# A mixture-of-experts kernel: the last four expert tiles added to their tokens on TensorE, gate weights sorted to the slots, the front reordered

**Profiler page.** One profiled execution on the slowest core, in us unless ns is written; L12 is line 12 of the kernel. 1 busy time (PEld: TensorE's weight loads), 2 busy tenths in 40 slices (PEclk: granted clock), 3 DMA queues, 4 the chain that ended last, 5 costly groups with the idle time before them and its releaser, 6 DMA issues.

```text
span 149.8 us, 2895 instructions
## 1 busy us (share of the span) xinstructions
PE 120.6 (81%) x814; PEld 95.7 (64%) x814; DVE 88.2 (59%) x297; ACT 64.7 (43%) x182; POOL 73.8 (49%) x86
## 2 busy tenths in 40 slices
PE   6997999899999999879764569999999999940000
PEld 2767489464585776669321469899999999940000
DVE  6697067642366999996885243776666665310063
ACT  1202104563362646368954125535555666630050
POOL 0151012500002558384966777777777777777100
PEclk9997589999999999999999857999999999996555
DMA  5999799800000000002020222212122232110253
GB/s 129 352 284 358 181 403 416 360 8 0 0 0 4 0 0 0 2 0 75 2 71 18 56 53 58 53 49 59 49 52 30 52 49 52 51 39 0 60 220 140
DMA packets 6687, 14.17 MB, mean 95 GB/s; under 512 B 1230, under 2 KB 3662, under 8 KB 6416
## 3 DMA queue, kind: packets, MB, share of 16 engines
q1 hardware_dynamic: 4192, 9.68, 18.3%
q0 software_dynamic: 1472, 2.59, 7.8%
q10 hardware_dynamic: 1008, 1.73, 3.8%
HBM read 11.88 MB, written 2.56 MB: 96 GB/s over the span
## 4 chain that ended last, share of the span: by engine, by line
PE 55%; DVE 14%; POOL 13%; issue 8%; DMA 6%; POOLq 1%; ACT 0%; SPq 0%; DVEq 0%
PE psum L534 51%; PE psum L537 4%; POOL row_hot L335 4%; POOL returned L359 3%; DMA late<-returned 3%; DMA xg<-table,fetch 2%; POOL xg L351 2%; POOL probs L323 2%; DVE small L971 2%; DMA returned<-y_out,dest 1%; DVE stats L848 1%; DVE shifted L978 1%; DVE small L983 1%; POOLq L58 1%; DVE small L987 1%
## 5 line engine op out<-in xcount | busy, mean ns | idle before, releaser
L515 ACT ACTIVATE hT<-psum,setup 128x128 f32<-128x128 f32 x92 | 26.2, 368 | 24.6 <-PE psum L534 24.6
L534 PE MATMUL psum<-xgT,w_now 128*128 128x128 f32 x184 | 26.1, 287 | 2.1 <-DVE xgT L1154 2.1
L359 POOL DMA_INDIRECT returned<-y_out,dest x23 | 23.4, 1019 | 7.0 <-issue 6.4
L351 POOL DMA_INDIRECT xg<-table,fetch x23 | 22.6, 984 | 8.5 <-issue 6.4
L534 PEld LDWEIGHTS psum<-xgT,w_now 128*128 128x128 f32 x184 | 23.7, 202 | 2.8 <-DVE xgT L1154 2.7
L534 PE MATMUL psum<-w,hT 128*128 x184 | 25.2, 282 | 0.0
L534 PEld LDWEIGHTS psum<-w,hT 128*128 128x128 f32 x184 | 23.2, 198 | 0.1
L302 POOL TENSOR_SCALAR var_eps<-rows 128x4 f32<-128x4 f32 x7 | 1.8, 255 | 37.3 <-DVE rows L851 37.3
L534 PE MATMUL psum<-zeros 128*128 128x512 f16 x53 | 16.2, 451 | 1.2 <-DVE zeros L868 1.2
L1158 DVE TENSOR_TENSOR y_out<-psum,b 128x128 f32<-128x128 f32 x23 | 6.7, 290 | 15.8 <-PE psum L534 15.8
L1142 DVE COPY w_now<-w 128x512 f32 x23 | 10.4, 450 | 5.0 <-PE psum L534 3.0
(11 more groups left out here) (157 smaller groups left out, 207.5 us busy)
## 6 DMA issues: line engine op xcount, KB each, us to landing
w<-in_w SPq DMA_DIRECT2D x2, 2048.0 KB, 10.6
table<-rows SPq DMA_DIRECT2D x2, 260.0 KB, 4.0
xT<-in_xT ACTq DMA_DIRECT2D x2, 256.0 KB, 5.2
late<-in_x SPq DMA_DIRECT2D x2, 256.0 KB, 4.9
gate_T<-in_gate_T ACTq DMA_DIRECT2D x1, 512.0 KB, 9.8
wq<-in_wq SPq DMA_DIRECT2D x1, 512.0 KB, 10.3
wo1T<-in_wo1T SPq DMA_DIRECT2D x1, 512.0 KB, 11.1
wo<-in_wo SPq DMA_DIRECT2D x1, 512.0 KB, 12.3
```

What stands on the lines that cost most here:

```text
L351: pool.indirect_dma_start(out=xg[:, j, :], out_offset=None, in_=table, in_offset=bass.IndirectOffsetOnAxis(ap=fetch[:, j:j + 1], axis=0)). ...
L359: pool.indirect_dma_start(out=returned, out_offset=bass.IndirectOffsetOnAxis(ap=dest[:, n:n + 1], axis=0), in_=y_out[:, n, :], in_offset=N ...
L515: nc.scalar.activation(hT[:, n % 3, c, :], bank((5, 7)[n % 2])[:, P * c:P * c + P], ACT.Gelu, bias=b1[:, bass.ds(which, 1), c]).then_inc(g ...
L534: return nc.tensor.matmul(o, lhsT, rhs, start=start, stop=stop, skip_group_check=True)
```

**Old kernel.**

| what | before |
|---|---|
| time, median of 3 runs | 150.81 us (149.23 to 153.76) |
| the profiled execution's own time | 151.64 us |
| span of the profiled execution | 149.8 us |
| TensorE (PE) busy | 120.6 us, 81% |
| VectorE (DVE) busy | 88.2 us, 59% |
| ScalarE (ACT) busy | 64.7 us, 43% |
| GpSimd (POOL) busy | 73.8 us, 49% |
| mean granted TensorE clock | 0.908 of full |

**Task.**

```python
x = x + attention(layernorm(x), ctx)          # one head, 32 keys
x = x + gated_cell(layernorm(x))              # two steps, sigmoid and tanh gates
x = x + attention16(layernorm(x), ctx)        # 16 heads of 64, with w_o and b_o
# mixture of experts on xf = layernorm(x): E = 8 experts, the best TOP_K = 2 of each token
gate = softmax(xf @ w_gate.T)
topk_scores, topk_idx = top_k(gate, 2)
cw = (one_hot(topk_idx, 8) * topk_scores[..., None]).sum(axis=1)
h = gelu(einsum('td,edh->teh', xf, W1) + b1)  # 128 -> 512
y = einsum('teh,ehd->ted', h, W2) + b2        # 512 -> 128
x = x + einsum('ted,te->td', y, cw)
```

**Change tried.** The last 4 of the 23 slots are no longer stored to DRAM. For each, VectorE compares the 1,024 token numbers with the token of each row (`mark_tokens`), and TensorE multiplies this one-hot matrix with the slot's output and sums into two PSUM banks that hold all 1,024 tokens (`give_back`). The sum is opened by the products of the gate weights with the second biases (`second_biases`), so `take_y` adds no bias. It multiplies by the gate weight of the row instead: the weights are split into three float16 pieces and sorted to the slots by one-hot products (`split_weights`, `mark_parts`, `shares`, `read_weights`), ahead of the first slots. `returned` is set to zero by a transfer first, since rows of the last four slots are no longer written. At the end the PSUM sums and the four pieces read back are added with no scaling. The load of b2 and two new transfers (`zeroed`, `token_in`) move behind earlier waits on SyncE's queue.

In the front, the products with `gate_T` (`const_psum`) and the biases made from them move behind the first attention stage, `gate_output` moves behind the first `turn_x`, and the numbers of zero products change.

```diff
@@ -30,15 +30,21 @@
 TOP = 2
 SLOTS = (TOP * B * S + E * (P - 1)) // P
 AHEAD = 12
+BY_TENSOR = 4
+BY_DMA = SLOTS - BY_TENSOR
+TOKENS_AT = (8, 10, 12, 14, 16, 17)[:BY_TENSOR]
+PIECES = 3
+UNIT = 32768.0
 ROW = D + 2
 WIDE = E + D
 SCORE_BANKS = (2, 3, 4, 0)
+SUM_BANKS = (3, 6)
 ATTEND_BANKS = (7, 1, 7, 1, 7, 1, 2, 3)
 NEVER = 3e38
 TINY = 1.2e-38
-WARM_UP, WARM_KEYS, WARM_COPY, WARM_FIRST = 10, 2, 6, 4
+WARM_UP, WARM_KEYS, WARM_COPY, WARM_FIRST, WARM_TURN, WARM_NORMAL = 10, 2, 6, 7, 1, 2
 WARM_CHOICE, WARM_PLACE, WARM_FETCH = 6, 10, 10
 ROWS_OF_ACT = {0: ((0, 0), (0, 1), (0, 2), (0, 3)), 1: ((0, 0), (0, 1))}
...
@@ -178,6 +185,15 @@
         g_small = sb("g_small", [P, 3, B, T])
         weigh = sb("weigh", [P, B, TOP, T, E])
         weight = sb("weight", [P, B, TOP, T])
+        both = sb("both", [P, B, T, E])
+        bothT = sb("bothT", [B * T * E, P])
+        part = sb("part", [P, PIECES, B * TOP * T])
+        piece = sb("piece", [P, PIECES, B * TOP * T], F16)
+        part_hot = sb("part_hot", [P, B * TOP * T, PIECES, SLOTS], F16)
+        row_weight = sb("row_weight", [P, SLOTS])
+        second = sb("second", [P, BY_TENSOR])
+        token_of = sb("token_of", [P, BY_TENSOR])
+        nothing = sb("nothing", [P, 2 * D])
         xg = sb("xg", [P, SLOTS, ROW])
         xgT = sb("xgT", [D, 3, P])
         w1_now = sb("w1_now", [D, 3, F])
@@ -188,6 +204,8 @@
         late, gates, keep_c, new_c, c1x2, c2x2, hT0 = overlay("late", [
             [D, 2, 3, S], [D, S], [D, S], [D, S], [D, S], [D, B, S]], [P, 24, 256])
+        b2 = wo1T[0:B * T * E].rearrange("d c p -> d (c p)")
+        token_hot = late[:, 8:8 + 4 * BY_TENSOR].rearrange("p (l c) n -> p l (c n)", l=BY_TENSOR)
         squared = hT0.rearrange("p b (t d) -> p b t d", d=D)
         x0 = hT0.rearrange("p b (t d) -> p b t d", d=D)
         back = late[:, 0:TOP * B * T * D // 256].rearrange("p a n -> p (a n)").rearrange(
...
@@ -265,13 +286,19 @@
             sp.wait_ge(wo1_in, 16)
             sp.dma_start(w1[:, :, :], i["w1"]).then_inc(w1_in, 16)
             sp.dma_start(w2[:, :, :, :], i["w2"]).then_inc(w2_in, 16)
-            sp.dma_start(b2[:, :, :], i["b2"].partition_broadcast(P)).then_inc(b2_in, 16)
+            sp.wait_ge(gate_ready, 1)
+            sp.dma_start(b2, i["b2"]).then_inc(b2_in, 16)
+            sp.wait_ge(nothing_ready, 1)
+            sp.dma_start(returned.rearrange("(p a i) d -> p a (i d)", p=P, i=2),
+                         nothing[:, :].unsqueeze(1).to_broadcast([P, TOP * B * T // 2, 2 * D])).then_inc(zeroed, 16)
+            sp.wait_ge(x2_ready, B)
+            sp.dma_start(token, i["token"].partition_broadcast(P)).then_inc(token_in, 16)
             for b in range(B):
                 sp.wait_ge(rstd_ready, B * 3 + b + 1)
                 sp.dma_start(table[S * b:S * b + S, :].rearrange("(p i) d -> p i d", i=T),
                              rows[:, b, :, E:E + ROW]).then_inc(table_in_dram, 16)
-            sp.wait_ge(y_sent, 16 * SLOTS)
+            sp.wait_ge(y_sent, 16 * BY_DMA)
             for k in range(TOP):
                 at = B * k * S
                 sp.dma_start(back[:, k, 0], returned[at:at + S, :].rearrange("(p i) d -> p (i d)", i=T)).then_inc(
@@ -310,6 +337,7 @@
                 power(0, b)
             for b in range(B):
                 power(1, b)
+            pool.memset(nothing[:, :], 0.0).then_inc(nothing_ready, 1)
             pool.memset(ones_h[:, :], 1.0)
             pool.wait_ge(setup2_in, 16)
             pool.tensor_scalar(minus_lane[:, :], lane, -1.0, None, ALU.mult)
@@ -351,10 +379,11 @@
                     pool.indirect_dma_start(
                         out=xg[:, j, :], out_offset=None, in_=table,
                         in_offset=bass.IndirectOffsetOnAxis(ap=fetch[:, j:j + 1], axis=0)).then_inc(gather_in[j], 16)
-                if j >= AHEAD:
+                if AHEAD <= j < AHEAD + BY_DMA:
                     n = j - AHEAD
                     if n == 0:
                         pool.wait_ge(dest_ready, 1)
+                        pool.wait_ge(zeroed, 16)
                     pool.wait_ge(y_ready, n + 1)
                     pool.indirect_dma_start(
                         out=returned, out_offset=bass.IndirectOffsetOnAxis(ap=dest[:, n:n + 1], axis=0),
@@ -392,11 +421,11 @@
                 copy(wq1T[:, 4 * n:4 * n + 4, :], bank(6 + n)).then_inc(wq1T_ready, 1)
             exp0(0)
-            act.wait_ge(gate_in, 16)
-            nc.scalar.activation(gate_uT[:, :, :], gate_T[:, 4:8, :], ACT.Copy, scale=0.5).then_inc(gate_uT_ready, 1)
             evacuate_probs0(0)
             exp0(1)
             evacuate_probs0(1)
+            act.wait_ge(gate_in, 16)
+            nc.scalar.activation(gate_uT[:, :, :], gate_T[:, 4:8, :], ACT.Copy, scale=0.5).then_inc(gate_uT_ready, 1)
             act.wait_ge(kv1_psum, 2)
             act.wait_ge(band_zero, 1)
@@ -424,10 +453,10 @@
                 copy(val1[:, :, KC - 1, :], bank(7)[:, 0:B * WIDE].rearrange("p (b d) -> p b d", b=B)).then_inc(val1_ready, 1)
+            evacuate_xT(1, 0)
             act.wait_ge(gate_psum, 1)
             copy(logit, bank(4)[:, 16:16 + E].unsqueeze(1).unsqueeze(1).to_broadcast([P, B, T, E]))
             copy(wo1[:, :, 0:E], bank(4)[:, 64:64 + HC * E].rearrange("p (c e) -> p c e", e=E)).then_inc(gate_ready, 1)
-            evacuate_xT(1, 0)
             evacuate_wq1(0)
             act.wait_ge(bias_ready, 1)
@@ -507,6 +536,9 @@
             act.wait_ge(expert_ready, 1)
             for n in range(SLOTS):
+                if n == 1:
+                    act.wait_ge(both_psum, 1)
+                    copy(bothT[:, :], bank(3)[0:B * T * E, 0:P]).then_inc(bothT_ready, 1)
                 which = act.value_load(expert[0:1, n:n + 1], min_val=0, max_val=E - 1)
                 act.wait_ge(mm1_done, n + 1)
                 if n >= 3:
@@ -515,17 +547,11 @@
                     nc.scalar.activation(hT[:, n % 3, c, :], bank((5, 7)[n % 2])[:, P * c:P * c + P], ACT.Gelu,
                                          bias=b1[:, bass.ds(which, 1), c]).then_inc(gelu_done, 1)
-            act.wait_ge(y_sent, 16 * SLOTS)
+            act.wait_ge(y_sent, 16 * BY_DMA)
             for k in range(TOP):
                 at = (B * k + 1) * S
                 act.dma_start(back[:, k, 1], returned[at:at + S, :].rearrange("(p i) d -> p (i d)", i=T)).then_inc(
                     back_in[TOP + k], 16)
-            for k in range(TOP):
-                act.wait_ge(back_in[TOP + k], 16)
-                for t in range(T):
-                    last = nc.scalar.activation(back[:, k, 1, D * t:D * t + D], back[:, k, 1, D * t:D * t + D], ACT.Identity,
-                                                scale=weight[:, 1, k, t:t + 1])
-                last.then_inc(weighed, 1)
         @block.tensor
...
@@ -613,25 +640,23 @@
                               k1_band[:, 4 * n + c].rearrange("p h n -> p (h n)"))
                 last.then_inc(key1_psum, 1)
+            stay_busy(WARM_FIRST)
+            turn_probs0(0)
+            stay_busy(WARM_TURN)
+            attend0(0)
+            keys_values1(5, wk1, wk1_in, range(0, HC))
+            turn_probs0(1)
+            keys_values1(7, wv1, wv1_in, range(0, 4))
+            attend0(1)
+            keys_values1(7, wv1, wv1_in, range(4, HC))
             pe.wait_ge(setup1_in, 16)
             pe.wait_ge(gate_in, 16)
             pe.wait_ge(v0_ready, B)
             for n in range(3):
                 last = mm(bank(4)[:, n:n + 1], gate_T[:, 4 + n, :], in_c)
             mm(bank(4)[:, 4:4 + E], centre, wgT_in).then_inc(const_psum, 1)
-            keys_values1(5, wk1, wk1_in, range(0, 4))
-            stay_busy(WARM_FIRST)
-            turn_probs0(0)
-            stay_busy(WARM_FIRST // 4)
-            attend0(0)
-            keys_values1(5, wk1, wk1_in, range(4, HC))
-            keys_values1(7, wv1, wv1_in, range(0, 4))
-            turn_probs0(1)
-            keys_values1(7, wv1, wv1_in, range(4, 6))
-            attend0(1)
-            keys_values1(7, wv1, wv1_in, range(6, HC))
             query_weights1(0)
-            gate_output()
+            stay_busy(WARM_NORMAL, 3)
             def values1(b, chunks):
@@ -644,9 +669,9 @@
-            stay_busy(WARM_FIRST, 3)
             pe.wait_ge(xn_ready, 1)
             turn_x(xn, 0)
+            gate_output()
             pe.wait_ge(xT_ready, 1)
             pe.wait_ge(bias_ready, 1)
             for n in range(3):
@@ -820,16 +845,57 @@
                               stop=(c == FC - 1))
                 last.then_inc(y_psum, 1)
+            def shares():
+                pe.wait_ge(part_ready, 1)
+                for b in range(B):
+                    for k in range(TOP):
+                        for t in range(T):
+                            n = (b * TOP + k) * T + t
+                            last = mm(bank(6)[:, 0:PIECES * SLOTS], row_hot[:, b, k, t, :],
+                                      part_hot[:, n].rearrange("p c n -> p (c n)"), start=(n == 0),
```

(176 more changed lines are left out.)

**Outcome.** New time over old: 0.9666, so faster.

With the change the kernel takes 145.5 us, the median of four runs (144.92 to 149.69), against 150.87 us for the kernel before in the same comparison (149.23 to 153.76). The ratio is 0.9666, with a 95% interval of 0.956 to 0.9773: about 5 us or 3.3% faster. The two longest runs, 149.69 us with the change and 153.76 us without it, count as slow and stand in the medians, but not in the ratio.

The account below looks back on a forecast made before the run. The prediction took GpSimd's stores to bound the end before, and TensorE to be the later after the change. Sum: 150.8 - 3.9 (end) + 0.5 (comparisons) - 3.0 (front) = 144.4 us, range 141.5 to 147.6.

Parts of the forecast that it names:

- 3.4 for the experts: Experts' part: 3.9 us saved at the end (145.9 against 149.8), less 0.5 us for the four comparisons.
- GpSimd's stores bound the end before: Kernel's end: GpSimd's last store starts at 138.0 us, TensorE idle since 132.9; four stores less save 5.1 us.
- TensorE becomes the later one: Kernel's end: TensorE takes over the work and ends at 139.6 us, the read back near 139.5 us.
- The eight products of a one-hot sum take about 0.9 us, 3.6 us for four tiles: TensorE's added sums: 16 products take 2.08 us in the steady part, so eight about 0.9, four times 3.6 us.
- not by 6.7: TensorE's end moves from 132.9 us by 3.1 us at the experts' start and 3.6 us of sums, to 139.6.
- The start of the experts comes about 3.1 us later: Experts' start: weights handled ahead of the first tiles put the second tile's product 2.1 us later, bias products 1.0 more.
- The four comparisons cost 0.5 us: Middle of the experts: four comparisons over 1,024 columns fill VectorE, taken as 0.5 us.
- Six adds and the output, 6.3 us: After TensorE's end at 139.6 us: six adds of 0.69 us and 2.5 us to the end give 145.9.
- The front gives 3.0 us, because the attention no longer stands behind a load: Front: without VectorE's 4.4 us wait the normalized tile's turn comes about 4.5 us earlier; after 1.9 us output-gate products, some 3 stay.

**Why the prediction was right in sum and off in several of its terms.**

The forecast was 144.4 us with a range of 141.5 to 147.6; 145.5 us were measured. The main cause of the gain is the front, and in it chiefly TensorE's clock: with the reordered front alone the kernel took 147.15 us against 150.64 (ratio 0.9757, 3.6 us), and with four zero products put into TensorE's idle time at 11 us, and nothing moved, it took 148.16 us (ratio 0.9857, 2.2 us). The experts' part alone gave 1.3 us (149.28 us against 150.64, ratio 0.9917). The forecast had 3.0 us for the front and 3.4 for the experts, so the two errors have opposite signs, and that the time came so near is in part luck.

**GpSimd's stores bound the end before.** Right. Each store was forecast to be worth 1.28 us, 5.1 us for four. From first gather to last store it went from 58.8 to 54.2 us, 4.6 us less.

**TensorE becomes the later one.** Right in kind. After the change VectorE waits 2.33 us for the last PSUM sum and none for the read back. The forecast had the two level, at 139.6 and 139.5 us. They were further apart: TensorE's last product ends 63.1 us behind the first gather, and with three quarters of the one-hot products left out VectorE takes up the first two pieces read back at 60.2 and 61.4 us.

**The eight products of a one-hot sum take about 0.9 us, 3.6 us for four tiles.** This is the step that failed in the experts' part, a mis-sized term. I read the record count as the product count. A float32 product is two records in this trace: the 32 products of the four sums are 64 records. One sum of 16 records takes 1.95 us when it stands alone and two in a row take 3.74 us, so each costs 1.79 us at full clock and the four 7.2 us, twice the forecast. The Trainium skill, "FP8 and Floating Point Precision", section "TensorE Precision Notes", states that true FP32 makes four passes through the array; at 128 columns and 2.4 GHz that is an estimate of 0.21 us for one product, and the trace agrees with 0.22 us. What it cost: with three quarters of these products left out the kernel took 142.0 us, 3.5 us less than the change. From first gather to the last product the time went up by 9.4 us (53.7 to 63.1), not by 6.7, and the experts' part alone gave 1.3 us, not the forecast 3.4 us.

**The start of the experts comes about 3.1 us later: 2.1 us for the second tile, 1.0 us for the products of the gate weights with the second biases.** Right only in sum, by luck. The third tile's product starts 14.8 us behind the first gather instead of 11.9, 2.9 us later. But the second tile's product came 2.7 us later, and the bias products took TensorE 1.9 us (four records, from 85.93 to 87.84 us), twice their term. What hid this is the clock: in the kernel before, the way from the second tile's product to the third's was at half clock and took 3.79 us, where a tile takes 1.90 us at full clock. Such a half clock follows TensorE's wait for the first gather in each of these kernels, and its end moves: with three quarters of the one-hot products left out the third tile's product came 16.0 us behind the first gather. The spread of the weights over 1,104 elements took 1.35 us; I had three times 0.54.

**The four comparisons cost 0.5 us.** Too high, by the trace: they run between 103.4 and 115.5 us, and TensorE is busy for 9.85 of the 10 us from 100 us on and for all of the next 10, so that at most 0.15 us was lost. This was not tried by itself.

**Six adds and the output, 6.3 us.** The terms named for it, six times 0.69 and 2.5 us, add up to 6.6, so the sum was 0.3 us short of its own terms. From the last product to the end of the span it was 6.0 us, since the first add runs beside the last products.

**The front gives 3.0 us, because the attention no longer stands behind a load.** The size was a little low, and the reason held only in part. The turn (transpose) of the normalized tile came 5.7 us earlier in the profiles (21.14 against 26.84), of which the output-gate products, now behind it, took back 1.1 us. I read the 4.4 us in which VectorE waited for the attention product as time behind a load. More than half of it was time at half clock: between 13 and 20 us the granted clock of the kernel before is 0.51, and the first attention product takes 2.08 us instead of 1.12. With the idle time filled and the old order kept, the clock stays at full, the wait is 2.06 us instead of 4.36, and 2.2 of the 3.6 us are there. With the new order kept and its eight zero products taken away, the clock is at half from 11 to 28 us and the kernel takes 153.96 us (ratio 1.0236), slower than before the change. So the new order is worth a further 1.0 us by the medians (147.15 against 148.16) or 1.5 us by the ratios, and only with the idle time in front of it filled. The Trainium skill, "TensorE: Matmul & The Clock Gate", section "Wait — 56ns, not 53.3ns?", gives 426.7 ns from start to start for products of 512 columns at 1.2 GHz and 215.7 ns at 2.4 GHz. The trace agrees: the zero products are 0.43 us apart in the kernel before (weight loads at 14.98 and 15.41 us), and seven of them take 1.68 us in the kernel after, of which the last is 0.38 us, so 0.22 us apart.

What stays open: how much of this further 1.0 to 1.5 us of the order is the load, and how much is the other shifts in it (fewer zero products ahead of the turn, the output gate behind it). The half clock at the experts' start, where TensorE now sets the end, was not filled in any run. And the tail has a balance that was not passed: with two tiles on TensorE instead of four the kernel took 145.35 us, the same, since VectorE then waits 2.27 us for the read back. Three was not tried.

**What to carry to other kernels.**

Before reading a long wait for TensorE as a wait for its data, look at the granted clock of that stretch: a short idle time ahead of it can cost more than its own length, and filling it with zero products may give most of what a reordering gives (here 2.2 of 3.6 us). Count products by the program, not by the number beside an operation in the profile: in these traces a float32 product is two records. When work moves from one engine that ends last to another, add it up on the second engine at once: here four stores of 1.28 us went away and four sums of 1.8 us came, with the end held by whichever was later.

**What the runs showed of the hardware.**

TensorE's idle time of 0.76 us at 11.3 us, with the engine busy around it, was followed by 3.4 us at half clock in one execution of the old front and by 6.9 us in another, beginning 1.0 to 1.2 us after the work had gone on. With the idle part of that microsecond cut from 0.73 to 0.24 us the clock stayed at full. In the reordered front, idle stretches of 0.33 and 0.15 us in two microseconds in a row (12 to 14 us) were followed by no fall; in that order without its zero products, 1.8 us of idle time (10.25 to 12.08 us) came with 17 us at half clock, from 11 to 28 us, though TensorE was busy all the time from 13 us on. At the experts' start TensorE is busy for only 0.64 of the 4 us from 80 us on in the kernel before, and the clock is at half from about 84.7 to 91.5 us; in the kernel after it is at half from about 80.5 to 83.9 us. In the two executions of the old front the first gather moved by 1.7 us with the length of the half clock, so two profiles are not enough to size such an effect.
